# Attention: row maxima carried as 24 contraction rows written on chip, six stack slots, bounces two batches ahead, clearing last

### Which function is being tuned?

```python
Q, K, V = split_heads(x @ Wq.T + bq), ...          # (8, 16, 256, 8)
attn_scores = einsum('bhid,bhjd->bhij', Q, K) / scale
QJ = einsum('bhid,hde->bhie', tanh(Q), J_attn)
attn_scores = attn_scores + lambda_attn * einsum('bhie,bhje->bhij', QJ, tanh(K))
attn_probs = softmax(attn_scores, axis=-1)
out = einsum('bhij,bhjd->bhid', attn_probs, V)     # then @ Wo.T + bo
```

### What was edited?

The three parts of a unit's maxima for 8 heads become 24 contraction rows that hold all heads' values. A constant selection of ones and zeros in the matching rows of `KS` picks one head's three rows. VectorE splits the maxima before the transposition, TensorE transposes the parts in bf16, ScalarE copies them out of PSUM and GpSimd spreads them over the heads. There are six stack slots, all loops over batches are unrolled, a bounce goes out two batches ahead of its stacks, and the clearing is issued after all of them.

```diff
-KALL = KROWS + PARTS
+MROWS = PARTS * (H // 2)
+KALL = KROWS + MROWS
-SLOTS = 4
+SLOTS = 6
@@ sync
-            bounce_out(0, 0)
-            stack(0, 0, 0)
-            stack(0, 1, 0)
-            bounce_out(1, 1)
-            stack(1, 0, 1)
-            max_row(0, 0, 0)
...
-            by_batch(sp, one)
+            bounce_out(0)
+            bounce_out(1)
+            for b in range(NB):
+                stack(2 * b)
+                stack(2 * b + 1)
+                if b + 2 < NB:
+                    bounce_out(b + 2)
+            for n in range(per_batch * NB):
+                sp.dma_start(cleared_rows[n:n + 1].rearrange("n p x -> (n p) x"), zero[:]).then_inc(cleared, 16)
@@ gpsimd
-            for q in range(SLOTS):
-                pool.memset(KS[q][KROWS:KALL], 1.0).then_inc(k_ones, 1)
-                pool.wait_ge(k_ones, q + 1)
+            def selects(q):
+                pool.tensor_copy(KS[q][KROWS:KALL], per_row(selF[KROWS:KALL], S)).then_inc(k_ready, 1)
+                pool.wait_ge(k_ready, q + 1)
+
+            def spread_max(u):
+
+                pool.wait_ge(maxT_ready, u + 1)
+                if u >= SLOTS:
+                    pool.wait_ge(cols_psum, (u - SLOTS + 1) * HU)
+                pool.tensor_copy(QS[u % SLOTS][KROWS:KALL],
+                                 mT[u % 2][KROWS:KALL].unsqueeze(1).to_broadcast([MROWS, HU, S])).then_inc(max_rows, 1)
+                pool.wait_ge(max_rows, u + 1)
...
+            for b in range(NB):
+                more = b + SLOTS // 2 < NB
+                if b > 1:
+                    v_of(b)
+                spread_max(2 * b + 1)
+                if more:
+                    pool.wait_ge(bounced[(b + 1) % 2], 16 * ((b + 1) // 2 + 1))
+                    split_first(pool, step, b + SLOTS // 2)
+                if b + 1 < NB:
+                    spread_max(2 * b + 2)
+                if more:
+                    split_rest(pool, step, b + SLOTS // 2).then_inc(split_ready, 1)
@@ scalar
+            def copy_max(u, hh):
+
+                act.wait_ge(maxT_psum, u + 1)
+                if u > 1:
+                    act.wait_ge(max_rows, u - 1)
+                act.activation(mT[hh][KROWS:KALL], psm[0:MROWS, 0:S], ACT.Copy).then_inc(maxT_ready, 1)
@@ tensor
             def max_transposed(u, hh):
-                pe.wait_ge(rows_maxed, (u + 1) * HU)
-                pe.transpose(psm[0:TPB * HU, 0:P], mx[:, hh].rearrange("p h t -> p (h t)"), ident[:]
-                             ).then_inc(maxT_psum, 1)
+                pe.wait_ge(parts_ready, u + 1)
+                for it in range(TPB):
+                    m = pe.matmul(psm[0:MROWS, it * P:(it + 1) * P], mp[hh][:, it].rearrange("p c h -> p (c h)"),
+                                  identB[:], start=True, stop=True)
+                m.then_inc(maxT_psum, 1)
...
-                    pe.wait_ge(max_rows[q], 16 * PARTS * (turn + 1))
...
+                if h == 0:
+                    pe.wait_ge(max_rows, u + 1)
```

More of the change, by code:

```diff
@@ L172, in attention @@
         KS = [sb(f"a_ks{i}", [KALL, HU, S], BF16) for i in range(SLOTS)]
-        mx = sb("a_mx", [P, 2, HU, TPB])
-        mr = sb("a_mr", [TPB * HU, P])
-        mp = [sb(f"a_mp{i}", [TPB * HU, PARTS, P], BF16) for i in range(2)]
+        mx = sb("a_mx", [P, 2, TPB, HU])
+        mr = sb("a_mr", [P, TPB, HU])
+        mp = [sb(f"a_mp{i}", [P, TPB, PARTS, HU], BF16) for i in range(2)]
+        mT = [sb(f"a_mT{i}", [KALL, S], BF16) for i in range(2)]
+        selF = sb("a_selF", [KALL, HU])
+        identB = sb("a_identB", [P, P], BF16)
         PT = sb("a_pt", [P, RING, TPB, S])
@@ L198, in attention @@
         bounced_rows = bounce.rearrange("b (c a) (d u h) t -> b c (a d) u (h t)", a=4, u=2, h=HU)
-        loaded, bounced = sem("loaded"), sem("bounced")
+        loaded, bounced = sem("loaded"), [sem(f"bounced{i}") for i in range(2)]
         norms = Norms(lambda name, shape: sb("a_" + name, shape), sem, 2)
@@ L207, in attention @@
         v_psum, v_ready, v_ones = sem("v_psum"), sem("v_ready"), sem("v_ones")
-        k_ones = sem("k_ones")
         first_split, split_ready = sem("first_split"), sem("split_ready")
@@ L212, in attention @@
         rows_psum, rows_maxed = sem("rows_psum"), sem("rows_maxed")
-        maxT_psum, maxT_ready, max_rows = (
-            sem("maxT_psum"), sem("maxT_ready"), [sem(f"max_rows{i}") for i in range(SLOTS)])
+        k_ready, max_rows = sem("k_ready"), sem("max_rows")
+        parts_ready, maxT_psum, maxT_ready = sem("parts_ready"), sem("maxT_psum"), sem("maxT_ready")
         cols_psum, exp_ready, pv_done = sem("cols_psum"), sem("exp_ready"), sem("pv_done")
@@ L220, in attention, with split_first, split_rest @@
         dve_step, act_step, pool_step = sem("dve_step"), sem("act_step"), sem("pool_step")
-        pool_passes, sp_passes = sem("pool_passes"), sem("sp_passes")
-        NLOAD = 11
+        NLOAD = 12
         block = ctx.enter_context(nc.Block())
[L227 to L239, removed]
+        def split_first(eng, step, b):
+            src, s = S4[:, :, b * S:(b + 1) * S], b % 2
             step.then(eng.tensor_copy(part[:, s, 0], src))
             step.then(eng.tensor_tensor(rest[:, s], src, part[:, s, 0], ALU.subtract))
+        def split_rest(eng, step, b):
+            s = b % 2
             step.then(eng.tensor_copy(part[:, s, 1], rest[:, s]))
@@ L255, in _ @@
             sp.dma_start(ident[:], io["ident"]).then_inc(loaded, 16)
+            sp.dma_start(selF[KROWS:KALL], io["sel"]).then_inc(loaded, 16)
             sp.wait_ge(zero_ready, 1)
@@ L258, in _, with bounce_out @@
             per_batch = cleared_rows.shape[0] // NB
-            def bounce_out(b, s):
-                if isinstance(b, int) and b == 0:
+            def bounce_out(b):
+                if b == 0:
                     sp.wait_ge(first_split, 1)
@@ L264, in bounce_out, with stack @@
                     sp.wait_ge(split_ready, b)
[L265 to L272, removed]
+                sp.dma_start(bounce[b:b + 1].rearrange("b c f t -> f (b c) t"),
+                             part[:, b % 2].rearrange("p c a t -> p (c a) t")).then_inc(bounced[b % 2], 16)
+            def stack(u):
+                q, (b, hh) = u % SLOTS, divmod(u, 2)
+                if u >= SLOTS:
                     sp.wait_ge(cols_psum, (u - SLOTS + 1) * HU)
-                    sp.sem_inc(sp_passes, 1)
-                sp.wait_ge(bounced, 16 * (b + 1))
-                src = bounced_rows[bass.ds(b, 1)].rearrange("b c r u x -> (b c) r u x")[:, :, hh]
+                sp.wait_ge(bounced[b % 2], 16 * (b // 2 + 1))
+                src = bounced_rows[b:b + 1].rearrange("b c r u x -> (b c) r u x")[:, :, hh]
                 for row, n, qp, kp in ((0, 3, 0, 0), (3, 2, 1, 0), (5, 1, 2, 0)):
@@ L317, in _ @@
         def _(pool):
-            step = Steps(pool, pool_step, passes=pool_passes)
+            step = Steps(pool, pool_step)
             pool.memset(zero[:], 0.0).then_inc(zero_ready, 1)
@@ L323, in _, with v_of @@
             pool.wait_ge(norms.rstd_ready, NCH)
-            for q in range(SLOTS):
-                pool.memset(KS[q][KROWS:KALL], 1.0).then_inc(k_ones, 1)
-                pool.wait_ge(k_ones, q + 1)
             step.then(pool.memset(Vb[:], 0.0))
-            def v_of(b, s):
-                pool.tensor_copy(Vb[:, s, :, :, 0:D + 1], V[:, bass.ds(b * TPB, TPB)]).then_inc(vb_ready, 1)
-            pool.wait_ge(qj_ready, 1)
-            split(pool, step, 1, 1).then_inc(split_ready, 1)
+            def v_of(b):
+                if b > 1:
+                    pool.wait_ge(pv_done, 4 * (b - 1))
+                pool.tensor_copy(Vb[:, b % 2, :, :, 0:D + 1], V[:, b * TPB:(b + 1) * TPB]).then_inc(vb_ready, 1)
+                pool.wait_ge(vb_ready, b + 1)
@@ L335, in _ @@
+            pool.wait_ge(qj_ready, 1)
+            split_first(pool, step, 1)
+            split_rest(pool, step, 1).then_inc(split_ready, 1)
+            pool.wait_ge(split_ready, 1)
+            pool.wait_ge(loaded, 16 * NLOAD)
+            selects(0)
+            selects(1)
             pool.wait_ge(v_ready, 1)
             for b in range(2):
-                v_of(b, b)
+                v_of(b)
             pool.wait_ge(qj_ready, NCH)
             pool.wait_ge(v_ready, NCH)
-            def split_next(b, s):
-                pool.wait_ge(bounced, 16 * (b - 1))
-                split(pool, step, b, s).then_inc(split_ready, 1)
@@ L346, in v_next @@
[L346 to L360, removed]
@@ L361, in _ @@
-            v_next(NB - 1, 1)
+            pool.wait_ge(bounced[0], 16)
+            split_first(pool, step, 2)
+            split_rest(pool, step, 2).then_inc(split_ready, 1)
+            pool.wait_ge(split_ready, 2)
+            spread_max(0)
+            for q in range(2, SLOTS):
+                selects(q)
+            for b in range(NB):
+                more = b + SLOTS // 2 < NB
+                if b > 1:
+                    v_of(b)
+                spread_max(2 * b + 1)
```

(121 more changed lines are left out.)

### What did one profiled run look like?

One profiled execution on the slowest core, in us unless ns is written; L12 is line 12 of the kernel. 1 busy time (PEld: TensorE's weight loads), 2 busy tenths in 40 slices (PEclk: granted clock), 3 DMA queues, 4 the chain that ended last, 5 costly groups with the idle time before them and its releaser, 6 DMA issues. The chain is left out here.

```text
span 1222.2 us, 13230 instructions
## 1 busy us (share of the span) xinstructions
PE 788.2 (64%) x3850; PEld 493.9 (40%) x3851; DVE 686.2 (56%) x1400; ACT 356.3 (29%) x616; POOL 524.7 (43%) x462
## 2 busy tenths in 40 slices
PE   3446665568473039789887428837767776579995
PEld 2213333334331038789886423212222222335552
DVE  5344444445589922223222397699999996622225
ACT  2313333335131003222222002754444440113331
POOL 5521222001232045767676121079999991350015
PEclk9758778778597559999989668769999999589997
DMA  1223333321500025657663520705354600611112
GB/s 52 90 67 131 115 115 114 114 89 71 209 0 17 0 45 202 202 206 265 214 199 119 224 89 9 121 14 106 99 115 96 118 20 1 257 42 31 36 33 63
DMA packets 65557, 125.55 MB, mean 103 GB/s; under 512 B 13838, under 2 KB 39736, under 8 KB 63074
## 3 DMA queue, kind: packets, MB, share of 16 engines
q1 hardware_dynamic: 58082, 111.61, 29.4%
q0 software_dynamic: 7424, 13.32, 4.5%
HBM read 99.64 MB, written 26.99 MB: 104 GB/s over the span
## 5 line engine op out<-in xcount | busy, mean ns | idle before, releaser
L1747 PE MATMUL m_acc<-m_hc,identity 128*128 128x512 f32 x256 | 126.8, 620 | 63.3 <-DVE m_hc L1622 61.5
L438 DVE TENSOR_REDUCE a_mx<-a_s 128x2 f32<-128x512 f32 x128 | 85.4, 686 | 135.8 <-PE a_s L540 134.7
L1461 POOL TENSOR_TENSOR m_dbu<-m_du,m_bs 128x1024 f32<-128x1024 f32 x64 | 151.7, 2404 | 3.4 <-DVE m_h L1611 3.4
L1611 DVE TENSOR_TENSOR_SCAN m_h<-m_da,m_dbu 128x1024 f32<-128x1024 f32 x64 | 144.5, 2279 | 1.6 <-ACT m_da L1525 1.6
L1081 DVE TENSOR_TENSOR e_a<-e_px,e_silu 128x480 f32<-128x480 f32 x64 | 42.1, 658 | 153.6 <-ACT e_silu L1046 150.2
L406 ACT ACTIVATE a_pt<-a_s 128x512 f32<-128x512 f32 x128 | 74.8, 598 | 175.6 <-PE a_s L549 174.7
L1525 ACT ACTIVATE m_da<-m_delta,m_nega 128x510 f32<-128x510 f32 x128 | 83.0, 680 | 118.0 <-DVE m_h L1611 109.9
L549 PE MATMUL a_s<-a_qs,a_ks 99*128 99x256 bf16 x256 | 60.5, 328 | 82.7 <-DMA a_qs<-a_mp 69.3
L1747 PEld LDWEIGHTS m_acc<-m_hc,identity 128*128 128x128 f32 x256 | 46.3, 194 | 135.8 <-DVE m_hc L1622 93.7
L1017 POOL DMA_INDIRECT pick_results<-e_out,e_idx_out x80 | 79.4, 993 | 42.4 <-issue 29.5
L1005 POOL DMA_INDIRECT e_g<-expert_rows,e_idx_in x80 | 77.1, 963 | 32.9 <-issue 19.5
(11 more groups left out here) (349 smaller groups left out, 1543.5 us busy)
## 6 DMA issues: line engine op xcount, KB each, us to landing
w<-in_w1T_dram SPq DMA_DIRECT2D x16, 1536.0 KB
m_bs<-state_inputs SPq DMA_DIRECT2D x16, 1024.0 KB, 8.6
w<-in_w2T_dram SPq DMA_DIRECT2D x16, 768.0 KB
pick_results<-a_zero SPq DMA_DIRECT2D x16, 512.0 KB, 3.9
c_z<-pick_results SPq DMA_DIRECT2D x16, 512.0 KB, 9.8
a_bounce<-a_part SPq DMA_DIRECT2D x8, 768.0 KB
m_cs<-state_inputs SPq DMA_DIRECT2D x16, 256.0 KB, 3.3
s_ug<-in_ug_dram SPq DMA_DIRECT2D x1, 3584.0 KB
```

Source lines behind the costliest of these rows:

```text
L438: dve.tensor_reduce(mx[:, hh, h, :], ps1[h % 2][:], AX.X, ALU.max, negate=True).then_inc(rows_maxed, 1)
L1461: pool.tensor_tensor(dBu[m % SRING][:], du[:, :, c * CH:(c + 1) * CH], row, ALU.mult).then_inc(dBu_ready, 1)
L1611: v.tensor_tensor_scan(hst[m % SRING][:].rearrange("p h t -> p (h t)"), dA[m % 2][:].rearrange("p h b t -> p (h b t)"), dBu[m % SRING][:]. ...
L1747: x = pe.matmul(acc[h][:], ident[:], hC[m % HRING][:, h, :], start=False, stop=(n == DS - 1))
```

### How long did it take before?

| what | before |
|---|---|
| median of 3 runs (lowest, highest) | 1217.28 us (1215.46, 1220.66) |
| profiled execution, its span | 1223.95 us, 1222.2 us |
| PE, DVE, ACT, POOL busy | 788.2, 686.2, 356.3, 524.7 us |
| first stack copy issued | 42.36 us |
| first and last by-columns matmul start | 85.2 us, 298.6 us |
| clearing of `results`, whole kernel | 16 DMAs of 512 KB |

### What was predicted before the run?

Attention was taken as bound by its transfers, not TensorE: 187 us of stacks and bounces from 43.5 us put the last by-columns matmul near 253, 46 us earlier; less 4 us, 1217.3 - 42 = 1175 us, range 1155 to 1194.

### What happened to the run time?

The kernel now needs 1.5% more time.

The changed kernel is slower: 1236.34 us median (1234.6 to 1241.56) against 1216.8 us before (1215.46 to 1220.66), a ratio of 1.0149 with a 95% interval of 1.0121 to 1.0178.

A forecast was written before the change was run, and what follows sets the result against it.

The forecast's parts named there:

- lets stacks run ahead, so the queue no longer idles: Transfer queue in attention: stacks run ahead, removing idling such as at 216 to 218 us; no separate size given.
- The sum, 187 us of transfers: Attention's transfers: 16 x 10.7 + 8 x 2 = 187 us from near 43.5 us; last stack lands near 231.
- The way to slower that was named: Clearing after all stacks: flows only at 80 GB/s, takes 105 us, ends at 336 us: 1241 us; slower given 0.03.
- 16 x 10.7 + 8 x 2 us: Attention's queue: 16 stacks at about 10.7 us each and 8 bounces at 2 us each, 187 us.
- 4 us given back: Attention's end: 4 us given back for later starts from the 46 us gained at the last by-columns matmul, leaving 42.
- The 10.7 us: Time per stack on the queue, from two stacks and one bounce taking from 42.4 to about 68 us.
- TensorE's 95.7 us of waiting for them: By-columns matmuls: TensorE waits 95.7 us for row maxima queued behind stacks; the change takes the maxima off the queue.
- The added copies: Maxima path: one ACT copy, 0.4 us, and one GpSimd copy, 1.9 to 2.2 us, per half batch, both hidden.
- a term of about 20 us in the queue: Clearing put behind all stacks: 16 times 0.5 MB, about 20 us at burst speed, running from 231 to about 251.
- deeper queueing could not help: Stack loads: a stack takes about 10.7 us, and deeper queueing will not shorten it.

### Why was the prediction wrong?

The forecast was 1175 us, 42 us faster; the kernel took 1236.3 us, 19.5 us slower.

**The main cause.** The kernel became slower because stacks that were ready to load stood behind a bounce that was not. A batch's split features go to DRAM (the bounce) and come back in another layout (the stacks, one for each unit, a half batch of 8 heads). SyncE issues its transfers in program order. The change puts the bounce of the batch after next before the stacks of the next one, and lets GpSimd finish that bounce's split only after maxima copies that need scores of the two units being computed. So stacks whose data had been sent to DRAM some 36 us before waited for the end of the computing: 113.4 us of waiting before bounces, no transfer at all for the last 8 us of a turn, then TensorE all but idle for 17.6 us while the stack loads. A batch takes 36.6 us instead of 29.7. With GpSimd doing the split before the maxima copies, and nothing else changed, the wait fell to 10.7 us, a batch to 24.1 us and the kernel to 1175.4 us; with SyncE issuing each bounce one batch later instead, it took 1191.8 us. So the order of work already there costs 61 us of the 1236 (58 us when each is set against the kernel before that ran beside it). In both orders the maxima still go the new way, so their chain of copies was not what held the changed kernel back.

**The step that failed.** The prediction said that the change "lets stacks run ahead, so the queue no longer idles". The queue idled more: nothing moved for the last 8 us of a 36.6 us turn, against 2 to 3 us of a 29.7 us turn before. The step was read from the number of slots and from the order on SyncE alone, with no look at what each of its waits stands on. Following one bounce back would have shown it: bounce, split, maxima copy, scores, and these need the previous stack. The sum, 187 us of transfers for 16 stacks and 8 bounces, then assumed an unbroken queue from 43.5 us on, with the last stack landed near 231 us; in fact the last stack copy was issued at 279.2 us.

**The way to slower that was named** was the clearing at the end, flowing at 80 GB/s for 105 us, which would have given 1241 us. It didn't happen: the core moved 334 GB/s from 279 to 290 us, SyncE's wait for the clearing ended near 313 us, and the last by-columns matmul starts at 315.4. That 1241 lies near the measured 1236.3 is chance. The real way to slower was not among the ones weighed, and slower had been given 0.03.

**What held.** Stacks and bounces were priced at 16 x 10.7 + 8 x 2 us, which makes 23.4 us a batch. With the split done early, where SyncE is held up by a full queue, a batch took 24.1 us, the last by-columns matmul started at 256.3 us (forecast 253, and 4 us given back) and the kernel took the 1175 us that were forecast. That is another order than the one forecast for, so it confirms the price and not the step above. The 10.7 us does not come out of the stretch named for it: two stacks and a bounce from 42.4 to 68 us leave, less 2 us for the bounce, 11.8 us a stack. Two stacks in a row at a full queue were 11.0 us apart, so the term was nearer than its source by luck. The maxima did leave the path: TensorE's 95.7 us of waiting for them are gone and its by-columns matmuls start 14.4 us earlier (the first stack copy alone goes out 4.5 us earlier, at 37.9 us, where 43.5 was forecast). Then 31.2 us are lost in the slower turns, which makes the 16.8 us by which the by-columns matmuls end later. The added copies cost what was taken for them, 0.37 us each on ScalarE and 1.89 us each on GpSimd. Their length did no harm; that the split stood behind them did, because they wait for scores.

**What was credited and brought nothing here.** Moving the clearing to the end was worth a term of about 20 us in the queue. With the bounce issued one batch later and the clearing put back between the batches the kernel took 1193.7 us, without that 1191.8 us. Four slots instead of six took 1190.7 us. Both hold for that order, where SyncE waits up to 15 us at a time for a bounce to land; for a queue that is always full neither was run.

**Why deeper queueing could not help.** While only stacks move, the DMA share stands at 0.19 and 0.13, that is 3 and 2 of 16 engines, the numbers of 16-row blocks in the larger copies. Two stretches of the kernel before (length, busy time of TensorE's matmuls and weight loads, VectorE, ScalarE and GpSimd, clock, DMA share, GB/s):

```profile
138.00:142.00 4.00, 0.00 (x0) 0.00 (x0) 0.00 (x0) 0.00 (x0) 0.00 (x0) 0.50 0.19 77
...
62.00:64.00 2.00, 1.22 (x5) 0.22 (x3) 1.63 (x3) 0.00 (x0) 0.00 (x0) 0.50 0.13 53
```

With each stack cut into copies of 16 rows, and the split done early, the same bytes let a batch go in 18.6 us and the kernel in 1129.3 us, against 24.1 and 1175.4 us with the large copies. The cut also doubles the number of copies and drops the broadcast; these were not tried apart. The Trainium skill's page "DMA: Bandwidth & Descriptors" (section "Rules for kernel authors") says that an outermost dimension of c < 16, such as a broadcast of c copies, keeps a transfer on at most c engines. These traces agree: the share is 0.19 and 0.13 where the copies' source has an outermost dimension of 3 and 2, and 1.07 where it is 16 rows.

### What carries over to other kernels?

An engine that only issues transfers is a queue with one head: for each issue that can wait, ask which later issues stand behind it and whether what it waits for needs one of those. Six slots and bounces two batches ahead brought this kernel nothing while such a ring was closed, so follow one item once around (transfer, compute, the helper engine's program order, next transfer) before a pace is written down. And when a queue is slow at a small DMA share, look at the form of its copies before its length.

### What did the runs show of the hardware?

The engines' share and the bytes do not go together. The copies of 48 rows moved 77 GB/s at a share of 0.19, about 26 GB/s for each of 3 engines. Twelve copies of 16 rows moved 131 GB/s at a share of 1.07, about 8 GB/s for each of 16. The stretch is that of the changed kernel with 16-row copies, while TensorE waits for a stack (columns: length, five engines' busy time, clock, DMA share, GB/s):

```profile
122.00:124.00 2.00, 0.00 (x0) 0.00 (x0) 0.00 (x0) 0.00 (x0) 0.00 (x0) 0.50 1.07 131
```

So spreading a load over all engines shortened it by far less than the ratio of engines (by these rates a stack of 768 KB, 786,432 bytes, would take 6 us against about 10), though with the clearing on the queue the core moved 334 GB/s at a share of 0.84 (changed kernel, 279 to 290 us). Why small copies run so slowly on each engine stays open: each moves 64 KB into 16 rows, and neither size nor rows was varied alone. TensorE's granted clock followed its work: 0.50 (1.2 GHz) where it stood idle, as in the rows above at 138 and at 122 us, and 0.98 (near 2.4 GHz) over a batch of 18.6 us in which stacks kept coming.
